# Key heads 0 to 3 on the first half of the stacks, and constant products on TensorE

### What does this kernel compute?

```python
q = (x @ Wq).reshape(B, S, H, dk).transpose(0, 2, 1, 3)      # B, S, H, dk = 4, 256, 32, 8
k = (x @ Wk).reshape(B, S, HKV, dk).transpose(0, 2, 1, 3)    # HKV = 8
v = (x @ Wv).reshape(B, S, HKV, dk).transpose(0, 2, 1, 3)
q = _rope(q)
k = _rope(k)
qg = q.reshape(B, HKV, G, S, dk)                              # G = 4 query heads to a key head
scores = jnp.einsum('bhgqd,bhkd->bhgqk', qg, k) / jnp.sqrt(jnp.float32(dk))
mask = jnp.triu(jnp.full((S, S), jnp.finfo(jnp.float32).min, dtype=jnp.float32), 1)
attn = jax.nn.softmax(scores + mask, axis=-1)
```

### Which lines change?

Key heads are placed by `g // 4` instead of `g % 2`: heads 0 to 3 on partitions 0 to 63, heads 4 to 7 on partitions 64 to 127, with the columns of the query and key weights permuted to match. The loads of the stacks are issued half by half, and each half has its own semaphore. For batch 0 the scores of heads 0 to 3 contract over rows 0 to 63 alone and wait for the first half alone. Ten products of a constant tile with itself run on TensorE ahead of the projection, and eight more behind the turning of batch 0's maxima; the constant tile is now set first on GpSimd.

```diff
             def stacks(b):
-                sp.wait_ge(parts_out[b], 4 * 16)
                 if b >= 2:
                     sp.wait_ge(t_full, HKV * SLOTS * (b - 1))
-                for part, (j, n) in enumerate(((0, 3), (3, 2), (5, 1))):
-                    for par in range(2):
+                for par in range(2):
+                    sp.wait_ge(parts_out[b][par], 2 * 16)
+                    for part, (j, n) in enumerate(((0, 3), (3, 2), (5, 1))):
                         rows = slice(64 * par + 8 * j, 64 * par + 8 * (j + n))
                         sp.dma_start(QS[rows, b % 2, :, :].rearrange("p h n -> p (h n)"),
-                                     bc(qd[b, par, part].rearrange("p h n -> p (h n)"), 0, n)).then_inc(stacks_in[b], 16)
+                                     bc(qd[b, par, part].rearrange("p h n -> p (h n)"), 0, n)).then_inc(stacks_in[b][par], 16)
                         sp.dma_start(KS[rows, b % 2, par, :, :], kd[b, par, 0:n].rearrange("a p h n -> (a p) h n")
-                                     ).then_inc(stacks_in[b], 16)
+                                     ).then_inc(stacks_in[b][par], 16)
...
         def _(pool):
+            nc.gpsimd.memset(ones_b[:, :], 1.0).then_inc(ones_set, 1)
             nc.gpsimd.memset(KS[:, :, :, :, :].rearrange("p b a g n -> p (b a g n)").bitcast(U32), 0).then_inc(rows_clear, 1)
...
+            def keep_warm(n):
+                for _ in range(n):
+                    nc.tensor.matmul(ps[:, SB[0], :].rearrange("p (h j) -> p h j", h=4), ones_b[:, :], bc(ones_b[:, :], 1, 4),
+                                     start=True, stop=True)
+            pe.wait_ge(ones_set, 1)
+            keep_warm(10)
             pe.wait_ge(ld_x0, 48)
             project(0)
...
             def scores(b, g, units=range(SLOTS)):
-                par, gg = g % 2, g // 2
+                par, gg = g // 4, g % 4
+                rows = slice(0, 64 if b == 0 and par == 0 else P)
+                if gg == 0 and 0 in units:
+                    for half in range(2) if b > 0 and par == 0 else (par,):
+                        pe.wait_ge(stacks_in[b][half], 16 * (6 if b < 2 else 7))
                 if g == 0 and 0 in units:
-                    pe.wait_ge(stacks_in[b], 16 * (12 if b < 2 else 14))
...
-                                                   QS[:, b % 2, 4 * gg + i, 0:128],
-                                                   KS[:, b % 2, par, gg, 0:128],
+                                                   QS[rows, b % 2, 4 * gg + i, 0:128],
+                                                   KS[rows, b % 2, par, gg, 0:128],
...
             for g in range(HKV):
                 scores(0, g)
             turn_maxima(0)
+            keep_warm(8)
             for g in range(HKV + 1):
```

More of the change, by code:

```diff
@@ L287, in decoder_layer @@
         ones_ready = sem("ones_ready")
+        ones_set = sem("ones_set")
         proj_ready = sem("proj_ready")
@@ L294, in decoder_layer @@
         rem_a = sem("rem_a")
-        parts_out = [sem(f"parts_out{c}") for c in range(B)]
-        stacks_in = [sem(f"stacks_in{b}") for b in range(B)]
+        parts_out = [[sem(f"parts_out{c}{par}") for par in range(2)] for c in range(B)]
+        stacks_in = [[sem(f"stacks_in{b}{par}") for par in range(2)] for b in range(B)]
         maxrows_in = [sem(f"maxrows_in{b}") for b in range(B)]
@@ L437, in parts @@
                                  qp[64 * par:64 * par + 64, c].rearrange("p a e n -> p (a e) n")
-                                 ).then_inc(parts_out[c], 16)
+                                 ).then_inc(parts_out[c][par], 16)
                     sp.dma_start(kd[c, par].rearrange("a (e p) h n -> (p h) (a e) n", e=2),
                                  kp[16 * par:16 * par + 16, c].rearrange("p a e n -> p (a e) n")
-                                 ).then_inc(parts_out[c], 16)
+                                 ).then_inc(parts_out[c][par], 16)
             def stacks(b):
-                sp.wait_ge(parts_out[b], 4 * 16)
                 if b >= 2:
                     sp.wait_ge(t_full, HKV * SLOTS * (b - 1))
-                for part, (j, n) in enumerate(((0, 3), (3, 2), (5, 1))):
-                    for par in range(2):
+                for par in range(2):
+                    sp.wait_ge(parts_out[b][par], 2 * 16)
+                    for part, (j, n) in enumerate(((0, 3), (3, 2), (5, 1))):
                         rows = slice(64 * par + 8 * j, 64 * par + 8 * (j + n))
                         sp.dma_start(QS[rows, b % 2, :, :].rearrange("p h n -> p (h n)"),
-                                     bc(qd[b, par, part].rearrange("p h n -> p (h n)"), 0, n)).then_inc(stacks_in[b], 16)
+                                     bc(qd[b, par, part].rearrange("p h n -> p (h n)"), 0, n)).then_inc(stacks_in[b][par], 16)
                         sp.dma_start(KS[rows, b % 2, par, :, :], kd[b, par, 0:n].rearrange("a p h n -> (a p) h n")
-                                     ).then_inc(stacks_in[b], 16)
-                if b >= 2:
-                    for par in range(2):
+                                     ).then_inc(stacks_in[b][par], 16)
+                    if b >= 2:
                         r = 64 * par + DATA_ROWS
                         sp.dma_start(QS[r:r + MAX_ROWS, b % 2, :, :].rearrange("p h n -> p (h n)").bitcast(F32), t["zeros"]
-                                     ).then_inc(stacks_in[b], 16)
+                                     ).then_inc(stacks_in[b][par], 16)
             def max_rows(b):
@@ L579, in _ @@
             nc.gpsimd.tensor_copy(delta[0:24, :, :], bc(delta8[:, :], 2, P)).then_inc(consts_ready, 1)
-            nc.gpsimd.memset(ones_b[:, :], 1.0).then_inc(consts_ready, 1)
             nc.gpsimd.memset(run[:, :], 0.0).then_inc(consts_ready, 1)
@@ L756, in high_w1 @@
                     for c in range(B):
-                        act.wait_ge(parts_out[c], 4 * 16)
+                        for par in range(2):
+                            act.wait_ge(parts_out[c][par], 2 * 16)
                     act.wait_ge(v_ready, 1)
                     act.wait_ge(wa_ready, 6)
-                    act.wait_ge(consts_ready, 9)
+                    act.wait_ge(consts_ready, 8)
                 act.wait_ge(w1_in[e % 2], 16 * (e // 2 + 1))
@@ L1016, in n_turned @@
                 if li == 0:
-                    dve.wait_ge(consts_ready, 9)
+                    dve.wait_ge(consts_ready, 8)
                 nc.vector.tensor_copy(nT[0:24, li % 2], ps[0:24, pb_bank("nT", li), 0:S // 2].bitcast(BF16)).then_inc(nT_read, 1)
@@ L1288, in _ @@
             project(3)
-            pe.wait_ge(consts_ready, 9)
+            pe.wait_ge(consts_ready, 8)
             pe.wait_ge(v_done, 1)
             def scores(b, g, units=range(SLOTS)):
-                par, gg = g % 2, g // 2
+                par, gg = g // 4, g % 4
+                rows = slice(0, 64 if b == 0 and par == 0 else P)
+                if gg == 0 and 0 in units:
+                    for half in range(2) if b > 0 and par == 0 else (par,):
+                        pe.wait_ge(stacks_in[b][half], 16 * (6 if b < 2 else 7))
                 if g == 0 and 0 in units:
-                    pe.wait_ge(stacks_in[b], 16 * (12 if b < 2 else 14))
                     if b == 1:
@@ L1318, in scores @@
                             ins = nc.tensor.matmul(bank[:, 256 * i:256 * i + 256],
-                                                   QS[:, b % 2, 4 * gg + 2 * u - 2 + i, 128:256],
-                                                   KS[:, b % 2, par, gg, 0:256],
+                                                   QS[rows, b % 2, 4 * gg + 2 * u - 2 + i, 128:256],
+                                                   KS[rows, b % 2, par, gg, 0:256],
                                                    start=False, stop=True, skip_group_check=True)
@@ L1650 @@
     i = {k.replace("L0_", ""): np.asarray(v) for k, v in inputs.items()}
-    wq = i["attn_Wq"].reshape(D, 4, 2, 4, 4, 2)
-    wk = i["attn_Wk"].reshape(D, 4, 2, 4, 2)
+    wq = i["attn_Wq"].reshape(D, 2, 4, 4, 4, 2)
+    wk = i["attn_Wk"].reshape(D, 2, 4, 4, 2)
     s = np.arange(S, dtype=f32)
@@ L1661 @@
         "xT": i["x"].reshape(N, D).T, "x": i["x"].reshape(N, D), "ctxT": i["ctx_512"].reshape(N, FIN).T,
-        "wq": wq.transpose(0, 5, 2, 4, 1, 3).reshape(D, 256),
-        "wk": wk.transpose(0, 4, 2, 3, 1).reshape(D, 64),
+        "wq": wq.transpose(0, 5, 1, 4, 2, 3).reshape(D, 256),
+        "wk": wk.transpose(0, 4, 1, 3, 2).reshape(D, 64),
         "wv": i["attn_Wv"],
```

### Where does the old version spend its time?

One profiled execution on the slowest core, in us unless ns is written; L12 is line 12 of the kernel. 1 busy time (PEld: TensorE's weight loads), 2 busy tenths in 40 slices (PEclk: granted clock), 3 DMA queues, 4 the chain that ended last, 5 costly groups with the idle time before them and its releaser, 6 DMA issues.

```text
span 618.2 us, 12528 instructions
## 1 busy us (share of the span) xinstructions
PE 428.0 (69%) x4017; PEld 284.8 (46%) x4018; DVE 404.7 (65%) x1084; ACT 314.6 (51%) x784; POOL 268.4 (43%) x324
## 2 busy tenths in 40 slices
PE   6735877597577887659867655445049999999920
PEld 3512344244444455335445443224037878887810
DVE  4949546536798678996478887824815556555427
ACT  1310531276277994468748676732316566556600
POOL 6000000138367675656569799991701122212212
PEclk9959899699886999879975656555559999999985
DMA  9331200072003321000029000001556666666423
GB/s 244 86 84 41 65 2 1 25 183 67 34 1 126 116 105 68 2 3 2 1 69 340 2 17 18 18 18 58 195 192 225 230 226 239 246 227 224 152 92 128
DMA packets 34680, 64.51 MB, mean 104 GB/s; under 512 B 4788, under 2 KB 27140, under 8 KB 31300
## 3 DMA queue, kind: packets, MB, share of 16 engines
q1 hardware_dynamic: 31384, 57.70, 28.4%
q0 software_dynamic: 1872, 5.13, 2.3%
q10 hardware_dynamic: 1380, 1.12, 0.6%
HBM read 30.49 MB, written 9.20 MB: 64 GB/s over the span
## 4 chain that ended last, share of the span: by engine, by line
PE 39%; DVE 24%; POOL 11%; ACT 8%; DMA 7%; issue 6%; SPq 3%; POOLq 0%; ACTq 0%; DVEq 0%
PE ps L1600 10%; DVE w L939 7%; POOL work L625 7%; PE ps L1613 5%; PE ps L1376 5%; ACT w L725 3%; PE ps L1615 3%; DVE work L1026 2%; POOL grv L622 2%; PE ps L1394 2%; PE ps L1450 2%; ACT work L741 2%; DVE work L1033 2%; DMA KS<-k_parts 2%; DMA y_rows<-work,dest 1%
## 5 line engine op out<-in xcount | busy, mean ns | idle before, releaser
L625 POOL TENSOR_SCALAR work<-work,grv 128x256 f32<-128x256 f32 x128 | 141.5, 1117 | 6.3
L939 DVE TENSOR_REDUCE w<-ps 128x2 f32<-128x512 f32 (+1 forms) x96 | 63.0, 686 | 38.7 <-PE ps L1310 35.2
L1450 PE MATMUL ps<-ident,work 128*128 128x128 f32 x256 | 53.5, 347 | 39.7 <-POOL work L625 34.3
L622 POOL TENSOR_TENSOR grv<-psums,mone 128x2 f32<-128x2 f32 x64 | 53.2, 831 | 63.7 <-ACT work L741 63.5
L857 ACT ACTIVATE work<-ps,b1T 128x128 f32<-128x128 f32 x184 | 52.2, 366 | 44.4 <-PE ps L1600 44.0
L1026 DVE SCALAR_TENSOR_TENSOR work<-ps,sself,work 128x256 f32<-128x256 f32 x128 | 55.6, 475 | 27.0 <-ACT work L735 26.8
L725 ACT ACTIVATE w<-ps 128x512 f32<-128x512 f32 x96 | 54.1, 604 | 35.6 <-PE ps L1349 24.8
L750 ACT ACTIVATE work<-ps 128x512 f32<-128x512 f32 x64 | 38.4, 600 | 57.5 <-PE ps L1450 57.4
L741 ACT ACTIVATE work<-work,mx 128x256 f32<-128x256 f32 x128 | 63.8, 506 | 5.3 <-DVE mx L1033 5.3
L1613 PE MATMUL ps<-w,work 128*128 x184 | 61.0, 379 | 2.1 <-DVE work L1212 2.1
L1450 PEld LDWEIGHTS ps<-ident,work 128*128 128x128 f32 x256 | 38.6, 179 | 51.6 <-POOL work L625 41.3
(11 more groups left out here) (195 smaller groups left out, 896.6 us busy)
## 6 DMA issues: line engine op xcount, KB each, us to landing
w<-in_w SPq DMA_DIRECT2D x14, 1024.0 KB, 7.1
KS<-w SPq DMA_DIRECT2D x12, 1024.0 KB
work<-w SPq DMA_DIRECT2D x11, 1024.0 KB, 4.6
work<-x_rows SPq DMA_DIRECT2D x23, 129.0 KB, 2.1
work<-in_w SPq DMA_DIRECT2D x2, 1024.0 KB, 7.0
w<-y_rows SPq DMA_DIRECT2D x8, 256.0 KB, 4.4
q_parts<-w SPq DMA_DIRECT2D x8, 192.0 KB, 2.8
w<-q_parts SPq DMA_DIRECT2D x8, 192.0 KB
```

The costliest lines, as they stand in the source:

```text
L622: nc.gpsimd.tensor_tensor(grv[:, n % 2, :], psums[:, n % RING, :], mone[:, :], ALU.pow).then_inc(recip_ready, 1)
L625: ins = nc.gpsimd.tensor_scalar(es[:, n % RING, i, :], es[:, n % RING, i, :], grv[:, n % 2, i:i + 1], None, ALU.mult)
L939: nc.vector.tensor_reduce(o, ps[:, s_bank(b, k), :].rearrange("p (h j) -> p h j", h=w), AX.X, ALU.max, negate=True).then_inc(s_free, 1)
L1450: ins = nc.tensor.transpose(ps[:, pb_bank("p", n), c0:c0 + 128], es[:, n % RING, i, 128 * jt:128 * jt + 128], ident[:, :])
```

### How fast was the old version?

| | before |
|---|---|
| time, median of 3 runs | 622.1 us (621.52 to 623.28) |
| the profiled execution's own time | 620.51 us |
| its span | 618.2 us |
| busy: TensorE (PE), VectorE (DVE), ScalarE (ACT), GpSimd (POOL) | 428.0, 404.7, 314.6, 268.4 us |
| chain that ended last, share by engine | PE 39%, DVE 24%, POOL 11%, ACT 8%, DMA 7%, issue 6%, SPq 3% |
| granted TensorE clock, 0 to 10 us, 30 to 40 us, 60 to 70 us | 1.00, 0.51, 0.66 |

### Did it help?

The edit saved 0.92% of the run time.

The changed kernel takes 616.54 us (median of 6 runs, 613.97 to 618.16) against 622.11 us (6 runs, 621.52 to 623.28): a ratio of 0.9908, 95% interval 0.9884 to 0.9932, or 5.6 us less. So the two traces, with spans of 616.0 and 618.2 us, show 2.2 us of the 5.6 us.

A forecast was written before the change was run, and what follows sets the result against it. Up to 64 us one serial chain, with the stacks its longest wait, then VectorE as the pace; 6.2 + 0.8 + 1 - 0.5 = 7.5 us saved should reach the end: 614.6 us, range 609.5 to 619.

The forecast's parts named there:

- The early start: Batch 0's first scores: heads 0 to 3 wait for six stack transfers, starting near 33.5 instead of 39.75 us, 6.2 us less.
- the V copy on ScalarE as the last wait: Before batch 0's first score: TensorE still waits for the V copy on ScalarE, ending at 33.13 us in the old rows.
- half of the old 15.9 us: Stack loads: six transfers take half the old batch's time from first issue at 23.75 us, landing at about 31.7 us.
- VectorE as the pace of the stage: Batch 0's scores and maxima: VectorE paces at 1.98 us per three maxima; twelve need 8 us, so the second half arrives in time.
- the 7.0 us that the prediction counted up to there: Saving up to batch 0's last maximum: 6.2 us from the early start and 0.8 us from the earlier rotation.
- The products ahead of the projection: First 16 projection products: from 5.57 towards 3.79 us, 1.8 us less, of which 0.8 us counts, as rotation needs constant loads.
- The products behind the maxima: Eight products in the wait ending at 62.45 us: delay nothing and may shorten the next score products by about 1 us.
- The 0.5 us held back for the maximum rows queueing behind other transfers: After batch 0's maxima: their rows may queue behind batch 1's stacks, costing 0.5 us.

### Why the prediction came out as it did

The forecast was 614.6 us, 609.5 to 619, or 7.5 us saved; measured were 616.54 us, 5.6 us saved. The direction and the range held, but the step that sets the pace of the scores failed, and a smaller term was worth nothing that could be found.

**The early start: right in time, not in what bounds it.** The prediction let the first score of batch 0 start near 33.5 instead of 39.75 us, since heads 0 to 3 wait for half the stack transfers. It started at 33.05 us. The prediction took the V copy on ScalarE as the last wait; that copy ended at 32.11 us, and the last of the six transfers landed at 32.91 us. The six took 10.2 us from the first issue, where half of the old 15.9 us had been estimated, and an issue 1 us earlier than before made up for part of it.

**VectorE as the pace of the stage: the step that failed.** The prediction took three maxima in 1.98 us from the rows of before and gave the first four heads 8 us. They took 11.4 us, 2.8 us a head (33.05 to 44.41 us), and TensorE, not VectorE, was the pace. This is the main cause of the gain's falling short of the forecast: of the 6.7 us won at the first score, 3.6 us were lost by the last maximum, where 3.1 us were left of the 7.0 us that the prediction counted up to there.

That the 64 rows are the cause is shown by changing the rows alone. With both halves waited for again, the stage from the first score to the last maximum took 20.86 us over 64 rows and 17.80 us over 128, the kernel 620.17 and 618.08 us. With the early start kept and heads 0 to 3 contracted over 128 rows, half of the queries' rows zero, the stage took 18.03 us instead of 21.21 us and the kernel 613.07 us (ratio to before 0.9874, 0.9803 to 0.9944, which takes in the changed kernel's 0.9908: what these rows cost is plain in the stage, not in the whole time).

The 64 rows cost time in two ways. First, TensorE's granted clock did not leave 0.50 (1.2 GHz) during these heads, with TensorE busy for 3.00 of every 3.00 us from 36 to 42 us; before, with products over 128 rows, it had reached 1.00 (2.4 GHz) some 4 us after the first score. Secondly, score products over 64 rows alternate with the products that add the causal mask, which stayed at 128 rows, and each change cost about 0.11 us: with the same columns, four score products held the next product back 0.54 us instead of 0.43 us at the same granted clock. A head took 2.81 to 2.89 us over 64 rows and 2.43 to 2.60 us over 128 rows, both at 0.50, and about 2 us at 1.00. So of the 3.6 us, by an estimate from these lengths, some 1.3 us are the alternation and some 2.3 us the clock. Whether the clock stayed low because only half the rows worked, or because of the alternation, is open: no kernel ran mask products over 64 rows too.

The Trainium skill, in "TensorE: Matmul & The Clock Gate", Part 1, "What's actually happening", says of the clock that "activity releases the throttle" and names 1.2 and 2.4 GHz as its levels. With 128 rows this case's traces agree: granted clock 0.50, then 1.00 after some 4 us of scores. With 64 rows they do not, if activity is read as the busy time of the profile: 11.4 us of it released nothing.

**The products ahead of the projection: right in kind.** They took the first 16 projection products from 5.57 to 3.84 us, but the rotation then waited for the constant loads and began at 11.18 instead of 11.78 us: 0.6 us, where 0.8 us had been forecast.

**The products behind the maxima: 1 us forecast, none found.** Without them the kernel took 616.62 us (ratio 0.9924, 0.9894 to 0.9954). They end at 56.9 us, and the granted clock was back at 0.50 when ScalarE freed the first bank and the next product could start, at 61.57 us. The 0.5 us held back for the maximum rows queueing behind other transfers was not needed either: from their first issue to the first product behind them it took 3.80 us before (58.65 to 62.45 us) and after (55.51 to 59.31 us).

**What the prediction left out.** With both halves waited for again and 128 rows, the kernel still took 618.08 us, ratio 0.9941 (0.9909 to 0.9972). So the rest of the change, the loads issued half by half with a semaphore each and the products, gives some 3.7 us, and the early start on 64 rows only some 2 us on top, by intervals that overlap. In the trace of that kernel the last maximum comes 2.2 us earlier than before. Of this, 0.8 us is the earlier rotation and 1.3 us the first stack transfer, issued 10.7 instead of 12.0 us after the rotation begins, as its half waits for two transfers of parts and not four. The six traces of kernels that load by halves have 10.4 to 11.5 us there, the two of kernels that do not 12.0 and 12.3 us. The products alone gave 0.9986 (0.9962 to 1.0011), nothing that can be told from zero.

**What stays open.** In the traces of the two kernels the gain is 6.7 us at the first score, 3.1 us at the last maximum and 2.0 us at the third head of the second pass over the scores (67.30 against 69.31 us), since there 32 products with V took 2.47 us at the low clock instead of 1.51 us; at the end it is 2.2 us. The medians show 5.6 us. Runs of one kernel spread over 3 us and more (613.97 to 618.16 us here), and the traced ones lie at opposite ends. No run shows how the other 3.4 us divide, so that the measured time came within 2 us of the forecast is in part luck.

### What carries over to other kernels?

Half the contraction rows is not a free way to start early: look at the granted clock of the stage and at the distance from product to product. If the clock stays low under full load, try all rows, with zeros in a buffer of their own where the data is not there yet; here that took the stage from 21.2 back to 18.0 us. Before work is moved earlier, take the pace of the moved stage at the level its own products will run at, not from the rows of the old form. Constant products are worth their place only if the work they are to speed up follows them closely and waits for nothing else: ten that ended 0.6 us ahead of the projection shortened it from 5.57 to 3.84 us, of which 0.6 us counted, and eight that ended 4.7 us ahead of the first product ScalarE let through gained nothing that could be found.

### What did the runs show of the hardware that had not been expected?

At equal columns, TensorE's granted clock tells score products over 64 rows, between mask products over 128, from score products over 128 rows. In four kernels with 64 rows it stayed at 0.50 through the four heads, 11 us for most of which TensorE counted as busy without a break, and rose only some 3 to 5 us after products over 128 rows had begun; in four kernels with 128 rows it rose about 4 to 6 us after the first score. The rows need not carry data: with zeros in 64 of the query rows it rose as well.

A change between products over 128 and over 64 rows is not free. At a granted clock of 0.50 it added about 0.11 us each time (0.54 against 0.43 us to the next product, 0.33 against 0.21 us), where the weights of the next product were no longer loaded ahead.
